# Row maxima of an attention kernel, transposed and stacked in two halves of the heads

### What does this kernel compute?

```python
# layer 0, x: (B, 112, 320), ctx: (B, 375, 512)
q_h, k_h, v_h = heads(x @ Wq), heads(text @ Wk), heads(text @ Wv)
text_out = softmax(q_h @ k_h.T * scale) @ v_h
text_probs = softmax((x @ Wq) @ (text @ Wk).T * scale)
sem = (text_probs @ text) @ ip.T * scale
ip_probs = softmax(q_h @ heads(ip @ Wk_ip).T * scale + 0.5 * sem) * spatial_mask
x = (text_out + ip_probs @ heads(ip @ Wv_ip)) @ Wout + bout + x
# layer 1, on that x
out = softmax(q @ k.T / 4) @ v + softmax(q @ k_ip.T / 4 + mask_of_boxes) @ v_ip
return out @ w_out + b_out + x
```

### Which lines change?

The heads are taken in two halves, 0 to 11 and 12 to 19. The step mT, once for each batch and layer, becomes two steps; each has its own transpose, its own copy on ScalarE and its own two DMAs and semaphore, so there are twice as many of each. The columns of row_max are laid out anew: the first half has columns 0 to 23, the second 32 to 47, since the second half is read from partition 32 on. The DMAs are issued by SP, which waits for the copy. The exp matmuls of head groups 0 to 2 wait for the first half alone, those of groups 3 and 4 for the second. The whole list ORDER is laid out anew. The order of heads in the max steps puts those of the first half mostly first. The diff, with two stretches of the list:

```diff
 
 
 
-HEAD_ORDER = [2 * p + r for j in range(QUADS) for p in range(j, PAIRS, QUADS) for r in range(2)]
+HALVES = ((0, 12), (12, HEADS))
+
+MAX_ROWS_BY = ("SP", "SP")
+
+LAST_OF_HALF = ((7, 15), (6, 14))
 
 
 WEIGHTS = ["k_text0", "k_ip0", "k_text1", "v_ip0", "v_text0", "v_text1", "k_ip1", "v_ip1"]
...
ORDER, one stretch, before and after:
-... 1.max.0.14 0.exp.1.4.1 0.exp.1.4.2 1.max.0.15 0.pv.1.3 0.pv.1.4 1.mT.0 0.oT.1.0 0.qs.1.3 0.oT.1.1 0.oT.1.2
-1.ks.0.2 1.v.1.0 1.exp.0.0.0 ...
+... 1.max.0.19 0.pv.1.2 1.mT.0.0 1.ks.1.0
+1.max.0.12 1.masked 0.exp.1.4.0 0.exp.1.4.1 1.max.0.13 0.exp.1.4.2 1.max.0.14 1.max.0.15 0.pv.1.3 0.pv.1.4 1.mT.0.1 0.oT.1.0
+1.exp.0.0.0 ...
ORDER, the end, before and after:
-... 2.exp.1.4.0 3.max.1.12 3.ks.1.3 2.exp.1.4.1 2.exp.1.4.2 3.qs.1.2 3.max.1.6 2.pv.1.3 3.max.1.14 2.pv.1.4 3.mT.1
-2.fill.7.324 2.oT.1.0 3.exp.1.0.0 3.exp.1.0.1 ... 2.store.1 3.store.1 3.out.1
+... 3.max.1.4 2.exp.1.2.2 2.exp.1.3.0 3.max.1.6 2.pv.1.2 3.mT.1.0 2.exp.1.3.1 2.exp.1.3.2 3.max.1.16 3.max.1.18 2.exp.1.4.0
+2.exp.1.4.1 2.pv.1.3 2.exp.1.4.2 3.max.1.12 3.max.1.14 3.exp.1.0.0 2.pv.1.4 3.exp.1.0.1 2.oT.1.0 3.mT.1.1 3.exp.1.0.2
+... 2.store.1 3.store.1 3.out.1 2.fill.7.324
...
     ROW_M = AUX + NMASK
     K_EXP = ROW_M + 2
     MARK = 64
+    PART = 32
     ROWS = [P, P, C - 2 * P]
     PAIR_W = 2 * S
     GROUP_W = 4 * S
...
         ip_v_loaded = sem("ip_v_loaded")
         ip_k_hi = sem("ip_k_hi")
         ip_k_done = sem("ip_k_done")
-        max_stacked = sem("max_stacked")
+        max_stacked = [sem(f"max_stacked{half}") for half in range(2)]
         prob_done = sem("prob_done")
         pv_full = sem("pv_full")
         att_done = sem("att_done")
...
                 stack(queue, q_st[place_of(b, lay)], q_stacked[lay], whole(q_hi), j, j, third)
             queue.wait_ge(*freed(b, "q", lay))
             stack(queue, q_st[place_of(b, lay)], q_stacked[lay], whole(q_lo), j, j, 1)
+
+        def stack_max(queue, b, lay, half, n):
+
+            first, end = HALVES[half]
+            row = PART * half + n * (end - first)
+            queue.wait_ge(*freed(b, "mT", lay, half))
+            queue.dma_start(words(q_st[place_of(b, lay)])[ROW_M + n:ROW_M + n + 1, first // 2:end // 2, :].rearrange("a p (r s) -> a (p r) s", r=2),
+                            words(max_rows)[row:row + end - first, :]).then_inc(max_stacked[half], 16)
 
         def stack_k(queue, b, lay, j):
             quad = (j + 2 * lay) % QUADS
...
                     sp.wait_ge(*freed(b - 1, "q", 0))
                     load(b)
                     load_x(b)
+                elif kind == "mT":
+                    for n in range(2):
+                        if MAX_ROWS_BY[n] == "SP":
+                            stack_max(sp, b, *step[1:], n)
                 elif kind == "qs" and (step[1] == 0 or step[2] % 2 == 0):
                     stack_q(sp, b, *step[1:])
                 elif kind == "ks" and step[1] == 1:
...
                 if lay == 0:
                     scaled(q_all_hi[:, :, :], src, SCALE).then_inc(q_hi_done[lay], 1)
 
-            def max_transposed(b, lay):
+            def max_transposed(b, lay, half):
                 if b + lay > 0:
 
-                    act.wait_ge(max_stacked, 32 * (2 * b + lay))
-                act.wait_ge(*filled(b, "mT", lay))
-                scaled(max_rows[0:2 * HEADS, :], bank(b, "mT", lay)[0:2 * HEADS, 0:S], -1.0).then_inc(free(b, "mT", lay), 1)
-
-            def stack_max(b, lay):
-
-                act.wait_ge(*freed(b, "mT", lay))
-                for n in range(2):
-                    act.dma_start(words(q_st[place_of(b, lay)])[ROW_M + n:ROW_M + n + 1, :, :].rearrange("a p (r s) -> a (p r) s", r=2),
-                                 words(max_rows)[HEADS * n:HEADS * n + HEADS, :]).then_inc(max_stacked, 16)
+                    act.wait_ge(max_stacked[half], 32 * (2 * b + lay))
+                act.wait_ge(*filled(b, "mT", lay, half))
+                first, end = HALVES[half]
+                rows = slice(PART * half, PART * half + 2 * (end - first))
+                scaled(max_rows[rows, :], bank(b, "mT", lay, half)[rows, 0:S], -1.0).then_inc(free(b, "mT", lay, half), 1)
 
             def probs(b, lay, g, c):
                 n = GROUPS * turn_of[b, lay] + g
...
                         act.wait_ge(const_loaded, 16)
                     queries(b, step[1])
                 elif kind == "mT":
-                    max_transposed(b, step[1])
-                    stack_max(b, step[1])
+                    max_transposed(b, *step[1:])
+                    for n in range(2):
+                        if MAX_ROWS_BY[n] == "ACT":
+                            stack_max(act, b, *step[1:], n)
                 elif kind == "residual":
                     residual(b)
                 elif kind == "exp":
...
 
                     dve.wait_ge(*freed(b, "sem", 0))
                 dve.wait_ge(*filled(b, *step))
+                half = h >= HALVES[1][0]
+                first, end = HALVES[half]
+                image = PART * half + h - first
+                text = image + end - first
                 if lay == 1:
 
                     t = bank_pair(b, *step)
-                    nc.vector.tensor_reduce(row_max[:, HEADS + h:HEADS + h + 2], t[0:S, :, IP1:T], AX_X, ALU.max)
-                    nc.vector.tensor_reduce(row_max[:, h:h + 2], t[0:S, :, 0:IP1], AX_X, ALU.max).then_inc(free(b, *step), 1)
+                    nc.vector.tensor_reduce(row_max[:, text:text + 2], t[0:S, :, IP1:T], AX_X, ALU.max)
+                    nc.vector.tensor_reduce(row_max[:, image:image + 2], t[0:S, :, 0:IP1], AX_X, ALU.max).then_inc(free(b, *step), 1)
                     return
                 t = bank(b, *step)
-                nc.vector.tensor_reduce(row_max[:, HEADS + h:HEADS + h + 1], t[0:S, IP0:T], AX_X, ALU.max)
+                nc.vector.tensor_reduce(row_max[:, text:text + 1], t[0:S, IP0:T], AX_X, ALU.max)
                 nc.vector.tensor_tensor_reduce(t[0:S, 0:IP0], t[0:S, 0:IP0], sem_f[:, 0:IP0], 1.0, LEAST,
-                                               ALU.add, ALU.max, row_max[:, h:h + 1]).then_inc(free(b, *step), 1)
+                                               ALU.add, ALU.max, row_max[:, image:image + 1]).then_inc(free(b, *step), 1)
 
             def sums(b, g, c):
 
...
 
             def scores(b, lay, g, c):
 
+                if c == 0 and 4 * g in (HALVES[0][0], HALVES[1][0]):
+                    pe.wait_ge(max_stacked[4 * g >= HALVES[1][0]], 32 * (2 * b + lay + 1))
                 if g == 0 and c == 0:
                     if lay == 0 and b == 0:
                         pe.wait_ge(q_aux_zeroed, 1)
                         pe.wait_ge(aux_stacked, 32)
-                    pe.wait_ge(max_stacked, 32 * (2 * b + lay + 1))
                 t = claim(b, "exp", lay, g, c)
                 place = place_of(b, lay)
                 for r in range(2):
...
                     max_of_head(b, *step[1:])
                 elif kind == "mT":
 
-                    evacuated(b, "max", step[1], HEAD_ORDER[-1 - step[1]])
-                    transposed(b, step, lambda t: [(t[0:P // 2 + 2, 0:S], row_max[:, :])])
+                    lay, half = step[1:]
+                    evacuated(b, "max", lay, LAST_OF_HALF[lay][half])
+                    columns = PART if half == 0 else P // 2 + 2
+                    transposed(b, step, lambda t: [(t[0:columns, 0:S], row_max[:, 0:columns])])
                 elif kind == "exp":
                     scores(b, *step[1:])
                 elif kind == "pv":
```

More of the change, by code:

```diff
@@ L47 @@
 ORDER = """
[L48 to L91, removed]
@@ L92 @@
-2.fill.7.324 2.oT.1.0 3.exp.1.0.0 3.exp.1.0.1 2.oT.1.1 3.exp.1.0.2 2.oT.1.2 3.exp.1.1.0 3.exp.1.1.1 3.exp.1.1.2 3.pv.1.0
-3.exp.1.2.0 3.exp.1.2.1 3.exp.1.2.2 3.pv.1.1 3.exp.1.3.0 3.exp.1.3.1 3.exp.1.3.2 3.pv.1.2 3.exp.1.4.0 3.exp.1.4.1
-3.exp.1.4.2 2.hsT.1 3.pv.1.3 3.pv.1.4 3.oT.1.0 3.oT.1.1 3.qs.1.3 3.oT.1.2 2.out.1 3.hsT.1 2.store.1 3.store.1 3.out.1
+0.ctx.0.0 0.ctx.0.1 0.qs.0.0 0.weight.0 0.ctx.0.2 0.warm.0 0.ks.0.0 0.weight.1 0.kt.0 0.weight.2 0.k.0.0 0.k.0.1 0.weight.3
+0.k.0.2 0.weight.4 0.q.0 0.v.0.0 0.gram.0 0.v.0.1 0.tp.0 0.tpn.0 0.begin.v.0.2 0.tpT.0 0.v.0.2 0.sem.0 0.semT.0 0.max.0.0
@@ new lines @@
+0.load.15 0.max.0.1 0.max.0.8 0.ks.0.1 0.max.0.9 0.max.0.2 0.ks.0.2 0.max.0.3 0.weight.5 0.max.0.10 0.begin.k.1.0 0.qs.0.1
+0.max.0.11 0.max.0.4 0.load.13 0.begin.v.0.3 0.max.0.5 0.ones.0 0.qs.0.2 0.qs.0.3 0.v.0.3 0.load.12 0.max.0.6 0.load.14
+0.max.0.7 0.max.0.16 0.ks.0.3 0.k.1.0 0.mT.0.0 0.weight.6 0.max.0.17 0.begin.k.1.1 0.max.0.18 0.max.0.19 0.max.0.12 0.k.1.1
+0.max.0.13 0.weight.7 0.begin.v.1.0 1.next 0.max.0.14 0.max.0.15 0.v.1.0 0.begin.v.1.1 0.mT.0.1 0.ip.1 0.masks.0 0.v.1.1
+0.v.1.2 0.ipk.1 0.mask.1 0.residual.0 0.exp.0.0.0 0.exp.0.0.1 0.exp.0.0.2 0.exp.0.1.0 0.ks.1.0 0.exp.0.1.1 0.exp.0.1.2
@@ new lines @@
+0.ks.1.1 0.exp.0.2.0 0.pv.0.0 0.exp.0.2.1 0.exp.0.2.2 0.pv.0.1 0.exp.0.3.0 0.exp.0.3.1 0.ipkT.1 0.wo.0 0.exp.0.3.2 0.pv.0.2
```

(40 more changed lines are left out.)

### What does the profiler show before the change?

One profiled execution on the slowest core, in us unless ns is written; L12 is line 12 of the kernel. 1 busy time (PEld: TensorE's weight loads), 2 busy tenths in 40 slices (PEclk: granted clock), 3 DMA queues, 4 the chain that ended last, 5 costly groups with the idle time before them and its releaser, 6 DMA issues.

```text
span 312.2 us, 7196 instructions; the slowest of 8 cores (308.9 to 312.2 us)
## 1 busy us (share of the span) xinstructions
PE 282.9 (91%) x2834; PEld 245.2 (79%) x2834; DVE 186.2 (60%) x573; ACT 136.3 (44%) x303; POOL 60.5 (19%) x109
## 2 busy tenths in 40 slices
PE   5699768999899999999999999999999888888895
PEld 3498558678799887897999888788988777676782
DVE  2873554665328786756376877653599576038433
ACT  2454304674321374773221755753220276444460
POOL 0815427000039000000291000000470000050000
PEclk9899997889999999999999999999999999999999
DMA  6999990016649204612394026304670003361001
GB/s 171 297 242 190 239 275 4 3 47 156 170 96 225 59 2 101 180 40 66 73 225 86 2 50 174 79 20 106 150 189 3 4 2 66 87 152 38 2 2 39
DMA packets 21891, 32.09 MB, mean 103 GB/s; under 512 B 5436, under 2 KB 17178, under 8 KB 21851
## 3 DMA queue, kind: packets, MB, share of 16 engines
q1 hardware_dynamic: 16802, 22.51, 28.2%
q0 software_dynamic: 3552, 7.83, 11.5%
q10 hardware_dynamic: 1504, 1.29, 1.5%
HBM read 11.93 MB, written 0.57 MB: 40 GB/s over the span
## 4 chain that ended last, share of the span: by engine, by line
PE 70%; DVE 8%; DMA 8%; ACT 4%; issue 3%; SPq 2%; POOL 2%; ACTq 1%; DVEq 0%; POOLq 0%
PE ring_banks L988 39%; PE outputs_pair L1140 10%; PE ring_banks L1117 8%; PE ring_banks L1102 6%; PE ring_banks L998 4%; DMA q_st<-max_rows 3%; DVE prob L792 3%; DMA k_st<-k_lo 2%; DMA ctx_in<-in_ctxT_dram 2%; SPq L377 2%; DVE row_max L775 2%; PE outputs_pair L1102 2%; ACT prob L590 2%; POOL w_lo L932 1%; ACTq L581 1%
## 5 line engine op out<-in xcount | busy, mean ns | idle before, releaser
L1117 PE MATMUL ring_banks<-q_st,k_st 103*125 103x224 f32 x240 | 43.4, 294 | 3.2 <-DMA q_st<-max_rows 2.3
L1102 PE MATMUL ring_banks<-k_st,q_st 96*112 96x376 f32 (+1 forms) x130 | 38.8, 365 | 8.3 <-DMA q_st<-q_lo 2.5
L988 PE MATMUL ring_banks<-w_hi,ctx_hi 128*125 128x320 f32 (+1 forms) x128 | 41.7, 326 | 3.0 <-issue 2.8
L792 DVE TENSOR_TENSOR prob<-ring_banks,semT 125x448 f32<-125x448 f32 x60 | 33.9, 618 | 15.9 <-PE ring_banks L1117 12.7
L1117 PEld LDWEIGHTS ring_banks<-q_st,k_st 103*125 103x125 f32 x240 | 34.5, 189 | 10.0 <-DMA q_st<-max_rows 3.5
L988 PE MATMUL ring_banks<-w_hi,ctx_lo 128*125 128x320 f32 (+1 forms) x128 | 40.0, 312 | 0.0
L1140 PE MATMUL outputs_pair<-prob,val 125*17 125x112 f32 x1280 | 38.8, 265 | 1.3 <-ACT prob L590 1.1
L988 PE MATMUL ring_banks<-w_lo,ctx_hi 128*125 128x320 f32 (+1 forms) x128 | 39.9, 312 | 0.0
L590 ACT ACTIVATE prob<-prob 125x448 f32<-125x448 f32 x60 | 32.9, 578 | 14.6 <-DVE prob L792 14.2
L377 POOL DMA_DIRECT2D q_st<-q_hi x16 | 8.8, 555 | 156.6 <-ACT q_hi L505 155.8
L780 DVE CUSTOM_DVE_ANT_0 ring_banks<-ring_banks,sem_f 112x298 f32<-112x298 f32 x80 | 37.2, 465 | 0.0
(11 more groups left out here) (145 smaller groups left out, 499.9 us busy)
## 6 DMA issues: line engine op xcount, KB each, us to landing
ctx_in<-in_ctxT_dram SPq DMA_DIRECT2D x4, 752.0 KB, 6.8
k_st<-k_hi POOLq DMA_DIRECT2D x16, 141.0 KB, 3.4
k_st<-k_hi SPq DMA_DIRECT2D x16, 141.0 KB, 2.6
...
```

What stands on the lines that cost most here:

```text
L792: nc.vector.tensor_tensor(prob[0:CT, n % 2, c * GROUP_W:(c + 1) * GROUP_W].rearrange("p (h s) -> p h s", h=4), bank(b, "exp", 0, g, c)[0:C ...
L988: last = nc.tensor.matmul(dst, *terms[t], start=(t == 0), stop=(t == n - 1))
L1102: last = nc.tensor.matmul(t[0:S, 0:TP], q_st[place][0:rows, p, r * S:r * S + S], k_st[place][0:rows, p, :], start=True, stop=True)
L1117: last = nc.tensor.matmul(t[0:CT, r * PAIR_W:r * PAIR_W + PAIR_W], k_st[place][0:K_EXP, p, c * CT:c * CT + CT], q_st[place][0:K_EXP, p, :] ...
```

### How long did it take before?

| what | before |
|---|---|
| time, median of 3 (range) | 318.19 us (316.19 to 319.58) |
| profiled execution, its own time | 313.98 us |
| its span, slowest core (all cores) | 312.2 us (308.9 to 312.2) |
| TensorE busy | 282.9 us, 91% |
| VectorE busy | 186.2 us, 60% |
| ScalarE busy | 136.3 us, 44% |
| GpSimd busy | 60.5 us, 19% |
| granted clock, mean over cores | 0.977 to 0.989 |
| four transposes on TensorE near the end | 0.59 us |

### What happened to the run time?

The changed kernel takes 302.49 us (median of 4, 301.1 to 304.99), against 317.19 us for the kernel before in the same comparison: a difference of 14.7 us. In some executions the cores of one die run slower: the ratios leave such executions out and the medians don't, and the median of the kernel before lay between 315.0 and 318.2 us from one comparison to the next.

What follows compares the result with a forecast made beforehand. TensorE was taken to bound the kernel, busy 282.9 of 312.2 us. Savings of 2 us at the end and about 3 us elsewhere, less 1.2 us, net about 4 us off 318.2: 314.2 us, range 309 to 318.5.

Steps and rivals of the forecast that it cites:

- the size of the saving by TensorE's idle time: Waits before the first scores, 2.3 us idle and 3.5 us overlapping weight loads, would go for the most part.
- the other seven: Handoffs of maxima before the last one: together about 3 us saved.
- the last stretch: End of the kernel, TensorE idle 6.2 of 32 us, write landing 2.02 us before scores: 2 us saved.
- The eight transposes: Added on TensorE by splitting the maxima: about 1.2 us, by the 0.59 us that four took.
- The step on ScalarE's queue: ScalarE loses 16 issues of 0.728 us, 11.6 us in all; at 44% busy it seldom sets the end.
- The list: New order of steps: whatever it takes out of start and end comes besides TensorE's idle time; no size given.
- Eight more copies: Added on ScalarE for the second halves: 0.257 us each, 2.1 us, off the path.
- SP's queue: Gains 32 issues of the writes of maxima at 0.728 us each, about 23 us.
- would hold up the stacking: Slower case: SP delays keys and queries some 1.5 us at three batch crossings, about 324 us; over 1% slower 0.08.

### Why the prediction had the direction right and the size wrong

Forecast were 314.2 us, a range of 309 to 318.5, and a gain of 4 us net; measured are 302.5 against 317.2 us, a gain of 14.7 us.

**The main cause.** The first scores of a batch and layer need no longer wait for the whole handoff, and the list is laid out for it: at four of the eight handoffs scores stand close behind the second transpose or ahead of it, and at the others other products do. The changed kernel, made to wait for both halves again at every handoff, took 326.0 us (+23.5), and made to wait at the last handoff alone, with the old filler put back, it took 307.1 us (+4.6). By the traces that last place is worth 4.2 us, as it is 13.3 us from the transpose to the last product before and 9.1 after on every core: somewhat under a third of the whole gain. The rest of the 4.6 us goes with the granted clock, which fell behind the wait on five of the eight cores of that run (0.66 to 0.74 over 5 us) and stayed at 1.00 there in both kernels. Of the combinations that were run, only the whole change gains:

| list | maxima | writes issued by | time, us |
|---|---|---|---|
| old | one piece | ScalarE | 317.2 |
| old | one piece | SP | 316.4 |
| old | halves | ScalarE | 331.1 |
| old | halves | SP | 326.3 |
| new | one piece | ScalarE | 338.8 |
| new | halves, first scores held for both | SP | 326.0 |
| new | halves | ScalarE | 321.6 |
| new | halves | SP | 302.5 |

The costs of undoing a part (23.5 us for the early release, 19.1 for the queue) add up to more than the 14.7 us gained: where a part is taken away, the new list has nothing at hand that covers the wait, as the old one had. They show what the fast kernel rests on; they aren't shares of the gain. The new list with one piece and SP issuing is missing from the table.

**The step that failed: the size of the saving by TensorE's idle time.** The prediction took the 2.3 us that TensorE idled before the scores, and the 3.5 us of their loads, as what could be won, said that the rest was covered by products in hand, and gave the last handoff 2 us and the other seven 3 us together. At the last handoff the trace before shows 3.5 us from the transpose to the scores, with only 1.01 us called idle; about 2 us are filler products that nobody reads, counted in the 282.9 us of busy time and in the 25.83 us of the last stretch. The prediction also had no product of another batch left there, while transposes of batch 2's outputs stood behind the filler. The early release was worth 4.2 us there by the two traces, and 4.6 by the run that undid it. The stretches with the start and the seven other handoffs gave 9.2 us in the traces (3.7 + 0.0 + 1.9 + 3.7), where 3 were forecast for the handoffs and nothing for the start; no run divides the 9.2 us between them. That only idle time can be won didn't hold either: of the 12.9 us that the span lost, idle time gave 7.2 (29.3 to 22.1) and busy time 5.7 (282.9 to 277.2), with eight more products. About 1.7 of the 5.7 us are the clock's, as the mean of the slowest core went from 0.984 to 0.989 (an estimate: 0.016 of 312.2 us less 0.011 of 299.3 us); the rest isn't resolved. The eight transposes that the prediction put at 1.2 us read 0.26 us each, overlapping with their neighbours, and no run isolates them.

**The step on ScalarE's queue was wrong in the changed kernel.** The prediction said that at 44% busy ScalarE seldom sets the end. In the old kernel that held: with SP issuing the 16 writes and 12 steps of SP moved behind them, 316.4 us against 316.5, ratio 1.001. But two halves need 32 issues, and with these on ScalarE in the changed kernel it took 321.6 us, 19.1 more. At the last handoff 1.32 us of issue stood between the copy and the next exp, TensorE then waited 1.03 us for a bank, and from the transpose to the last product it took 10.4 us in place of 9.1. But 4.3 of the 19.1 us arose before ScalarE had issued any of these writes. In the changed kernel SP waits for the first copy and only then issues the loads for the next batch, at 45 to 50 us; with ScalarE issuing they went out at 35 to 40 us, and seven of eight cores then waited 1.7 to 5.2 us for stacked keys, in place of 0.3 at most. So the move to SP does two things, neither of which had a price in the prediction: it keeps ScalarE free, and it holds those loads back. In the old list it gained nothing; in the new one the halves don't pay without it.

**The list was left out of the sum.** The prediction took the new list as something that may help start and end, and gave it no time. With the old list, the halves and SP, where the first transpose stood right behind its last head, the kernel took 326.3 us: TensorE waited 10.8 us for VectorE's maxima. With the new order of heads in the old list's places it took 330.1 us, and other waits came in. Of the lists that were run, only one with slack ahead of the first transpose and scores behind the second turned the cheaper handoff into time; whether a few more moves in the old list would do it too is open.

**What was right.** Eight more copies of 0.254 us cost nothing that can be seen. SP's queue did grow to 32 issues of 0.737 us. That SP, waiting for each copy, would hold up the stacking and make the kernel slower came to little: the chain after runs for some 14 us through SP's issues between 115 and 129 us and then a load of x, but TensorE's wait for it is this line of its waits in the changed kernel:

```profile
PE ring_banks L1007 <- DMA xT_in<-in_xT_dram: 0.9, 1, 0.9
```

It may be why the stretch from the start of layer 1's queries (q.1) in batch 0 to that in batch 1 gained nothing on this core, and 1.1 us by the median of the eight; no run tested that.

**What stays open.** The start became shorter. By the median of the eight cores q.1 of batch 0 starts at 83.7 us before and at 80.8 after. In the new list with the first scores held for both halves it also starts at 80.8 us, so that this gain isn't the early release's; with ScalarE issuing it starts at 86.1, and with one piece, issued by ScalarE, at 85.4. It goes with SP issuing, and so with the later loads for the next batch, but no run moves these alone. The run with the last handoff held, the same up to there, starts it at 82.1 us, so that some 1.3 us can lie between executions. What a list laid out anew for the old handoff could reach wasn't tried.
